# Eight fused stages: all weights sent for ahead of their stage, and the scan lane's work spread over three engines

### What does this kernel compute?

```
dt = clip(sigmoid(u @ dt_w.T + dt_b), 1e-4, 1)           # u: convolved rows, 256 channels
Bm, Cm = u @ B_w.T, u @ C_w.T                            # 16 states
dA = exp(clip(dt * A, -5, 5));  dB = dt * Bm * u
state = dA * state + dB + 1e-6                           # along the 256 rows
y = sum(state * Cm) + D * u;  y = (y * silu(z)) @ out_w.T
```

### What was edited?

Every stage's weights get a class with a `fetch`. Those of `l0a` to `l1a` have tiles that live until their last stage, or parts of a common tile `shared`; constants (masks, bf16 identity) are loaded once. The input comes in two pieces, and the fetches are issued in the load stage, or by SyncE inside an earlier stage's program; each stage waits for its weights only where it first uses them, with row statistics ahead of the wait. The last stage stores its rows in four pieces as they are done. `l1a`'s first two bond and damage buffers lie in `shared` as well, so the weights of `l1f`, which use the same part, are sent for behind its last batch. In `l1f` the gate transposes and bias products move from the end of a turn to its beginning.

In the scan stage the factor 0.5 of the step size goes into `w_bc`, `a_half` and `a_floor`, so one VectorE pass over dt remains; the skip product D*u is a TensorE product with a diagonal matrix into the PSUM sum; the split of B and C is done by ScalarE casts and by TensorE products with minus the identity, which subtract the part already cast from PSUM.

```diff
-def load_stage(nc, core, x):
+def load_stage(nc, core, x, early, wait_x):
...
+            eng.dma_start(core.X[:, 0:FIRST_ROWS, :], rows[:, 0:FIRST_ROWS, :]).then_inc(core.x_first, 16)
+            for weights in early[:1]:
+                weights.fetch(eng)
...
 # scan stage, SyncE
-                eng.wait_ge(weights_in, 16 * N_LOADS)
+                eng.dma_start(core.X[:, FIRST_ROWS:, :], rows_in[:, FIRST_ROWS:, :]).then_inc(core.x_rest, 16)
+                for later in early:
+                    later.fetch(eng)
 # scan stage, VectorE, step 6 of preparing a lane
-                        chain.link(eng.tensor_scalar(dt[n][:, :, :], dt[n][:, :, :], 0.5, 0.5, ALU.mult, ALU.add))
-                        chain.link(eng.tensor_scalar(dt[n][:, :, :], dt[n][:, :, :], 1e-4, 1.0, ALU.max, ALU.min))
-                        eng.tensor_tensor(dtu[n][:, :, :], dt[n][:, :, :], u_in[n][:, :, :], ALU.mult)
-                        eng.wait_ge(bc_in_psum, S.nth(i, n))
-                        chain.link(eng.tensor_copy(bc[n][:, :], pO[:, 0, :]))
-                        chain.link(eng.tensor_tensor(bc_rest[64:128, :], pO[64:128, 0, :], bc[n][64:128, :], ALU.subtract))
-                        chain.link(eng.tensor_copy(bc[n][64:128, :], bc_rest[64:128, :]))
-                        chain.link(eng.tensor_tensor(bc_rest[96:128, :], bc_rest[96:128, :], bc[n][96:128, :], ALU.subtract))
-                        chain.link(eng.tensor_copy(bc[n][96:128, :], bc_rest[96:128, :]))
-                        eng.sem_inc(lane_ready, 1)
+                        chain.link(eng.tensor_scalar(dt[n][:, :, :], dt[n][:, :, :], 2e-4 - 1.0, 1.0, ALU.max, ALU.min))
+                        eng.sem_inc(dt_ready, 1)
+                        eng.scalar_tensor_tensor(out=dtu[n][:, :, :], in0=dt[n][:, :, :], scalar=1.0, in1=u_in[n][:, :, :],
+                                                 op0=ALU.add, op1=ALU.mult)
 # VectorE, end of a lane
-                    for h in range(HALVES):
-                        ins = eng.scalar_tensor_tensor(out=y[n][:, h, :], in0=u_in[n][:, h, :], scalar=skip[:, h:h + 1],
-                                                       in1=pY[:, h, :], op0=ALU.mult, op1=ALU.add)
-                    chain.link(ins)
-                    eng.scalar_tensor_tensor(out=y[n][:, :, :], in0=y[n][:, :, :], scalar=0.5, in1=z_gate[n][:, :, :],
+                    eng.scalar_tensor_tensor(out=y[n][:, :, :], in0=pY[:, :, :], scalar=0.5, in1=z_gate[n][:, :, :],
 # TensorE
+                def less_hi(i, n):
+                    eng.wait_ge(hi_ready, S.nth(i, n))
+                    eng.matmul(pO[:, 0, :], minus_hi[:, :], bc[n][:, :], start=False, stop=True, skip_group_check=True)\
+                       .then_inc(mid_in_psum, 1)
+
+                def less_mid(i, n):
+                    eng.wait_ge(mid_ready, S.nth(i, n))
+                    eng.matmul(pO[:, 0, :], minus_mid[:, :], bc[n][:, :], start=False, stop=True, skip_group_check=True)\
+                       .then_inc(lo_in_psum, 1)
...
+                    if first == 0:
+                        eng.matmul(pY[:, half, :], skip_diag[:, half, :], u_in[n][:, half, :], start=True, stop=False)
...
+                        if w % U == 5:
+                            split(less_hi, i, w, last)
                         if w:
                             sum_states(i, w - 1)
...
+                        if w % U == 6:
+                            split(less_mid, i, w, last)
                         next_b(i, w, last)
 # ScalarE
+                        eng.wait_ge(bc_in_psum, S.nth(i, n))
+                        eng.copy(bc[n][:, :], pO[:, 0, :]).then_inc(hi_ready, 1)
...
+                def mid(i, n):
+                    eng.wait_ge(mid_in_psum, S.nth(i, n))
+                    eng.copy(bc[n][64:P, :], pO[64:P, 0, :]).then_inc(mid_ready, 1)
+
+                def lo(i, n):
+                    eng.wait_ge(lo_in_psum, S.nth(i, n))
+                    eng.copy(bc[n][96:P, :], pO[96:P, 0, :]).then_inc(bc_ready, 1)
...
+                        if rest and w % U == 6:
+                            lo(*owner)
                         if w + 1 < LANES * U:
-                            start_unit(i, w + 1)
+                            start_unit(i, w + 1, (lambda: mid(*owner)) if rest and w % U == 5 else None)
 # bond stage, SyncE, before the last turn's windows
+                eng.wait_ge(bond_used, S.turns * BATCHES + RING)
+                eng.wait_ge(dmg_used, S.turns * BATCHES + RING)
+                for later in early:
+                    later.fetch(eng)
                 load_windows(S.turns - 1)
 # dense stage, SyncE
+                for a, b in zip(cuts[:-1], cuts[1:]):
+                    eng.wait_ge(rows_done, b)
+                    eng.dma_start(rows[:, a * SEQ_TURNS:b * SEQ_TURNS, :], core.X[:, a * SEQ_TURNS:b * SEQ_TURNS, :])\
+                       .then_inc(stored, 16)
+                eng.wait_ge(stored, 16 * (len(cuts) - 1))
```

Where each set is sent for:

```
+FETCHED_IN = {"l0a": "load", "l0t": "load", "l0f": "load", "l1a": "load", "l1f": "l1a", "l2a": "l1f", "l2t0": "l1f",
+              "l2g0": "l2a", "l2t1": "l2a", "l2g1": "l2a", "l3f": "l2a", "l3a": "l2f"}
```

More of the change, by code:

```diff
@@ new lines, in __init__, with part @@
+        self.consts_in = ctx.enter_context(nc.semaphore("consts_in"))
+        self.zeroed = ctx.enter_context(nc.semaphore("zeroed"))
+    def part(self, first, shape):
+        size = 1
+        for n in shape:
+            size *= n
+        flat = self.shared[:, first:first + size]
+        if len(shape) == 1:
+            return flat
+        if len(shape) == 2:
+            return flat.rearrange("p (a b) -> p a b", a=shape[0])
+        return flat.rearrange("p (a b c) -> p a b c", a=shape[0], b=shape[1])
@@ new lines, with __init__, sb, late_stage @@
+class Weights:
+    def __init__(self, nc, ctx, core, name):
+        self.nc, self.ctx, self.core, self.name = nc, ctx, core, name
+        self.loaded = ctx.enter_context(nc.semaphore(f"{name}_weights_in"))
+    def sb(self, name, shape, dt=F32):
+        return self.ctx.enter_context(self.nc.sbuf_tensor(f"{self.name}_{name}", shape, dt))
+def late_stage(nc, core, weights):
+    with nc.Block() as block:
+        @block.sync
+        def _(eng):
+            for w in weights:
+                w.fetch(eng)
@@ new lines, with _ @@
+FIRST_ROWS = 4 * TILES
+def load_stage(nc, core, x, early, wait_x):
+    consts_in, zeroed = core.consts_in, core.zeroed
+    rows = x.rearrange("(n p) c -> p n c", p=P)
+    with nc.Block() as block:
+        @block.sync
+        def _(eng):
+            eng.dma_start(core.X[:, 0:FIRST_ROWS, :], rows[:, 0:FIRST_ROWS, :]).then_inc(core.x_first, 16)
+            for weights in early[:1]:
+                weights.fetch(eng)
+            eng.dma_start(core.mask[:, :], core.W["causal_mask"]).then_inc(consts_in, 16)
+            eng.dma_start(core.ident16[:, :], core.W["ident16"]).then_inc(consts_in, 16)
+            eng.dma_start(core.band[:, :], core.W["band_mask"]).then_inc(consts_in, 16)
+            if wait_x:
+                eng.dma_start(core.X[:, FIRST_ROWS:, :], rows[:, FIRST_ROWS:, :]).then_inc(core.x_rest, 16)
+                for weights in early[1:]:
+                    weights.fetch(eng)
+                eng.wait_ge(core.x_first, 16)
+                eng.wait_ge(core.x_rest, 16)
+                eng.wait_ge(consts_in, 48)
+        @block.gpsimd
+        def _(eng):
+            eng.memset(core.minus_half[:, :], -0.5).then_inc(zeroed, 1)
+            eng.memset(core.eps[:, :], EPS).then_inc(zeroed, 1)
+            eng.memset(core.e[:, :], 2.718281828459045).then_inc(zeroed, 1)
+            eng.memset(core.ident[:, :], 0.0).then_inc(zeroed, 1)
+            eng.wait_ge(zeroed, 4)
+            eng.affine_select(out=core.ident[:, :], in_=core.ident[:, :], compare_op=ALU.not_equal, fill=1.0,
+                              base=0, pattern=[[-1, P]], channel_multiplier=1).then_inc(zeroed, 1)
+            eng.wait_ge(zeroed, 5)
@@ L224, in _, with __init__, fetch, mamba_stage @@
                 eng.wait_ge(stored, 16)
-def mamba_stage(nc, core, W):
+class MambaWeights(Weights):
+    N = 10
+    def __init__(self, nc, ctx, core):
+        Weights.__init__(self, nc, ctx, core, "l0a")
+        self.w_in = self.sb("w_in", [P, 512])
+        self.w_conv = self.sb("w_conv", [P, 2, 4, 256])
+        self.w_dt = self.sb("w_dt", [P, 2, 256])
+        self.w_bc = self.sb("w_bc", [P, 2, P])
+        self.w_out = self.sb("w_out", [P, 2, P])
+        self.pick = self.sb("pick", [P, 32, P], BF16)
+        self.conv_b = self.sb("conv_b", [P, 2])
+        self.dt_b = self.sb("dt_b", [P, 2])
+        self.skip = self.sb("skip", [P, 2])
+        self.a_neg = self.sb("a_neg", [P, 2, 16])
+    def fetch(self, eng):
+        for dst, name in ((self.w_in, "in_proj"), (self.a_neg, "A_log"), (self.conv_b, "conv_b"), (self.dt_b, "dt_b"),
+                          (self.skip, "D"), (self.w_conv, "conv_w"), (self.w_dt, "dt_w"), (self.w_bc, "bc_w"),
```

(133 more changed lines are left out.)

646 lines of the change are left out of this document (358 added, 288 removed).

### What does the profiler show before the change?

One profiled execution on the slowest core, in us unless ns is written; L12 is line 12 of the kernel. 1 busy time (PEld: TensorE's weight loads), 2 busy tenths in 40 slices (PEclk: granted clock), 3 DMA queues, 4 the chain that ended last, 5 costly groups with the idle time before them and its releaser, 6 DMA issues. The chain is left out here.

```text
span 9038.9 us, 153236 instructions
## 1 busy us (share of the span) xinstructions
PE 7822.3 (87%) x53946; PEld 5545.3 (61%) x53946; DVE 6543.7 (72%) x12980; ACT 5590.6 (62%) x9939; POOL 1518.1 (17%) x1289
## 2 busy tenths in 40 slices
PE   6788777999897888888879999588888888889998
PEld 5666666666674544444457776466665666666666
DVE  7999999677566999999943333777764666666776
ACT  5777777788445888888824443255552555527885
POOL 0000000000121000100001111244440433310002
PEclk8889889999999999999989999799999999999999
DMA  1000000000000222222210000000000000000000
GB/s 32 0 0 0 0 0 0 2 0 0 10 0 17 77 77 77 81 81 82 86 62 0 0 0 2 7 1 0 0 0 11 0 0 0 0 4 6 0 0 22
DMA packets 54916, 166.39 MB, mean 18 GB/s; under 512 B 8362, under 2 KB 32000, under 8 KB 38016
## 3 DMA queue, kind: packets, MB, share of 16 engines
q1 hardware_dynamic: 54784, 164.65, 5.2%
HBM read 156.21 MB, written 8.42 MB: 18 GB/s over the span
## 5 line engine op out<-in xcount | busy, mean ns | idle before, releaser
L1990 ACT ACTIVATE l1a_bond<-l1a_bond,l1a_pos 128x512 f32<-128x512 f32 x1024 | 655.8, 718 | 139.7 <-DVE l1a_bond L1721 138.8
L857 ACT ACTIVATE l1f_hT<-l1f_pH,l1f_b 128x512 f32<-128x512 f32 x512 | 351.8, 687 | 503.9 <-PE l1f_pH L776 495.5
L395 DVE TENSOR_TENSOR_SCAN l0a_state<-l0a_decay,l0a_drive 128x1024 f32<-128x1024 f32 x256 | 584.3, 2282 | 34.0 <-ACT l0a_decay L581 34.0
L1721 DVE TENSOR_TENSOR l1a_bond<-l1a_a_bond,l1a_b_bond_in 128x2048 f32<-128x2048 f32 x256 | 585.0, 2285 | 22.6 <-DVE l1a_prod L1682 12.5
L711 DVE SCALAR_TENSOR_TENSOR l1f_r<-l1f_pY,l1f_gates,l1f_r 128x128 f32<-128x128 f32 x512 | 144.2, 345 | 622.6 <-PE l1f_pY L784 622.6
L2497 POOL TENSOR_TENSOR l2t_inv<-l2t_n,minus_half 128x16 f32<-128x16 f32 x128 | 420.0, 3281 | 1041.5 <-DVE l2t_n L2402 1041.2
L1725 DVE TENSOR_TENSOR l1a_dmg<-l1a_a_dmg,l1a_b_dmg 128x2048 f32<-128x2048 f32 x256 | 585.0, 2285 | 0.0
L1809 PEld LDWEIGHTS l1a_p<-l1a_prod,ident 128*128 128x128 f32 x4096 | 471.6, 193 | 165.0 <-DVE l1a_prod L1682 130.3
L494 PE MATMUL l0a_pY<-l0a_prod,ident 128*128 128x256 f32 x2048 | 563.7, 425 | 1.1 <-DVE l0a_prod L400 1.1
L1809 PE MATMUL l1a_p<-l1a_prod,ident 128*128 128x128 f32 x4096 | 489.4, 278 | 74.4 <-DVE l1a_prod L1682 70.0
L575 ACT ACTIVATE l0a_dta<-l0a_dt,l0a_floor,l0a_a_neg 128x255 f32<-128x255 f32 x1024 | 528.4, 590 | 3.6 <-DVEq L352 3.6
(11 more groups left out here) (475 smaller groups left out, 19188.4 us busy)
## 6 DMA issues: line engine op xcount, KB each, us to landing
l1a_window<-val_rows SPq DMA_DIRECT2D x128, 1024.0 KB, 4.7
val_rows<-l1a_val SPq DMA_DIRECT2D x32, 128.0 KB, 1.9
out<-rows SPq DMA_DIRECT2D x1, 4096.0 KB, 15.9
l1f_w<-L_ffn_W SPq DMA_DIRECT2D x1, 2048.0 KB
l2t_wqkv<-L_ffn_wqkv SPq DMA_DIRECT2D x2, 768.0 KB, 4.5
l0a_w_conv<-L_attn_conv_w SPq DMA_DIRECT2D x1, 1024.0 KB, 4.9
l0a_pick<-bc_pick SPq DMA_DIRECT2D x1, 1024.0 KB, 6.9
l0f_w<-L_ffn_w SPq DMA_DIRECT2D x1, 1024.0 KB, 6.6
```

The costliest lines, as they stand in the source:

```text
L395: chain.link(eng.tensor_tensor_scan(out=state[k][:, :, :].rearrange("p g s -> p (g s)"), data0=decay[k][:, :, :].rearrange("p g s -> p (g ...
L1721: eng.tensor_tensor(bond[b % RING][:, :, :, :], windows_of(a_bond, b), b_bond_in[:, half, :, :].unsqueeze(1).to_broadcast([P, BATCH, SEQS, ...
L1990: ins = eng.activation(bond[b % RING][:, j, :, :], bond[b % RING][:, j, :, :], ACT.Gelu, bias=pos[:, k:k + 1])
```

### How fast was the old version?

| what | value |
|---|---|
| median of 3 runs | 9041.93 us (9040.33 to 9042.94) |
| the profiled execution | 9040.63 us, span 9038.9 us |
| busy, share of the span | PE 87%, DVE 72%, ACT 62%, POOL 17% |
| granted TensorE clock, mean | 0.948 |
| scan on VectorE (`l0a_state`), whole stage | 256 x 2282 ns, 34.0 us idle before them, for `l0a_decay` |
| waits for weights: scan stage 8.8, `l0f` 13.2, `l2a` 18.3, `l2t` 13.0 (two) | us, beside those shown in rows below |
| last store, 4096 KB in one transfer | 15.9 us from issue to landing |
| `l1a`, tail of the last turn on VectorE | totals end at 4567.0 us, first window product at 4567.03, stage's last addition ends at 4611.9 |
| `l1f`, first VectorE operation | 4647.7 us |

### Did it help?

The edit saved 2.3% of the run time.

The kernel takes 8827.57 us (median of 4 runs, 8823.62 to 8832.70) against 9041.13 us for the kernel before in the same session: a ratio of 0.9765, 95% interval 0.9748 to 0.9782, or 213.6 us less. The forecast was 8812 us, between 8765 and 8865. The profiled execution has a span of 8821.8 us, 217.1 less than the 9038.9 of before.

The account below looks back on a forecast made before the run. It took VectorE to bind the scan stage (busy 1132 of 1200 us) and idle waits for weights to bind the stage ends; net gains of about 95 and 135 us gave 8812 us, between 8765 and 8865.

Parts of the forecast that it names:

- 3.2 us a lane, net about 95 us: Scan stage: work taken off VectorE saves 3.2 us a lane, 103 us over 32 lanes, net about 95 us.
- The two skip products: Scan stage: VectorE loses two products of 476 ns each per lane; TensorE was said to have time to spare.
- The casts go to and fro, 0.3 us a lane: Scan stage: casts pass between ScalarE and TensorE, some ahead of the lane's last unit; 0.3 us a lane taken off.
- The rival: Scan stage: three ScalarE-TensorE trips cost 8 us a lane, 256 us in all; kernel about 9065 us; slower given 0.03.
- Stage ends, "net about 135 us": Between stages: weight waits, short loads and most of the store go, less late or remaining loads; net about 135 us.
- 134 of waits: Between stages: the table's waits for weights, every engine idle, sum to 134 us with the input and go.
- 15 of short loads: Between stages: loads too short for the list, perhaps 15 us together by estimate, go as well.
- The input and the first weights: Program start: the 19.1 us input wait goes, but the first 2.8 MB of weights keep about 13 us.
- The 15 us by which the bond stage's sums were to start late: Bond stage's end: the expert stage's 4 MB, queued ahead of its last windows, delay the sums some 15 us.
- the 27.7 us: Ahead of the expert stage: the largest listed wait for weights, 27.7 us, with every engine said to be idle.
- The bond stage's own 17.5 us: Between stages: one of the listed waits for weights, 17.5 us with every engine said to be idle, counted as gain.
- Most of the 15.9 us: Program end: most of the 15.9 us store was to go.

### Why was the prediction right, and where its steps failed?

The time lay inside the range and 16 us over the forecast, in part by luck: the scan stage gained 13 us less than forecast, and the rest came out near its sum by terms that missed both ways. The measured outcome has two causes. The lane work taken off VectorE is worth 82 us of the 214: with that work alone put back, the kernel took 8912.65 us against 8827.57, and a lane of the scan stage 47.22 us against 44.58, in the mean of 31. The other 131 us were won at the starts of the stages and at the two ends of the program. With each stage's weights sent for by the stage itself, and nothing else changed, 55 of these came back as waits (8882.75 us); 25 at the program's start and 14 at its end are read from the two profiles; the other 38 no run has parted.

**Scan stage, "3.2 us a lane, net about 95 us": the direction held, the size missed.** Measured: 2.65 us a lane, 82 over 31 lanes. The step that failed is that every microsecond of VectorE's work counts, because it is busy 1132 of 1200 us, and that TensorE, busy 960, has time to spare for what it takes over. The two skip products (D*u, 0.95 us a lane) were counted in full and gave nothing. With them alone put back on VectorE the kernel took 8825.66 us and a lane 44.48 us, against 8827.57 and 44.58; in the steady lanes 44.94 against 45.23. On VectorE they stood in the stretch of a lane in which TensorE prepares the next one, from the normalisation of its rows to the scan just ahead of its pass over the step sizes. That stretch took 25.36 us with the skip products on VectorE and takes 25.64 with them on TensorE; the rest of the lane is 19.59 and 19.58. In one of these lanes TensorE works without a gap from 578.2 us to the spread of B, some 7 us; VectorE's next product needs that spread, and VectorE came 1.33 us too early. Work taken away there turned into a wait. That it is TensorE's own work which sets the pace there is read from such rows, and no run settles it. What did pay was the split of B and C and the pass over the step sizes, 47.23 - 44.48 = 2.75 us a lane; most of it lies in the rest of the lane, which was 21.97 us before. They were forecast at 2.27 by their durations, less 0.3 for the trips, and waits beside them went as well: without the skip move VectorE's idle time is 2.16 us a lane, against 2.69 before. TensorE's granted clock in the stage rose from 0.89 to 0.92 with the shorter lanes; whether that helped or only followed, no run parts.

**"The casts go to and fro, 0.3 us a lane": about right.** With the second and third parts of the split left out, one execution took 44.23 us a lane, 0.35 less (0.43 in the steady lanes). The rival, in which the same three trips cost 8 us a lane and the kernel 9065 us, did not come: the wait that they add on VectorE is 0.21 us ahead of one scan a lane. The longest wait for the decays, 1.08 us a lane, stands without the trips too, and was 1.07 before the change.

**Stage ends, "net about 135 us": the sum came out (131 by the medians, 135 in the profiled executions), but by terms that cancel.** The terms themselves, added as the forecast lists them, give about 145: 134 of waits, 15 of short loads and some 14 of the store, less 13 and 15, plus 10. Its premise that every engine stands idle through a wait for weights failed, as the third point shows.

- The input and the first weights were to save 15 us and saved 24.6. I had the 2.8 MB of weights cost 13 us behind the first rows; VectorE took its statistics of these rows at 8.4 us and was preparing the weights at 12.88 us already.
- The 15 us by which the bond stage's sums were to start late were 4.3 us, and only 1.4 at the stage's end. The expert stage's 4 MB were sent for from 4421.9 us on; the first window was there at 4441.6, when the totals had been ready since 4437.3. I had taken the 27.7 us that TensorE stood before the expert stage for the length of the load; the loads of the kernel before were issued from 4613.9 us on, and TensorE began at 4633.8. The timeline of VectorE in the changed kernel:

```profile
4436.77 0.55 DVE L1848 RECIPROCAL l1a_total<-l1a_total 128x64 f32<-128x64 f32 x1
4441.64 2.29 DVE L1856 TENSOR_TENSOR l1a_prod<-l1a_window,l1a_weight 128x2048 f32<-128x2048 f32 x1 [4.31 <-DMA l1a_window<-val_rows]
```

  From the end of the totals to the end of the stage's last addition it was 44.9 us before and is 46.3. That the 4 MB are the cause is shown by the kernel in which each stage sends for its own weights: there the first window product followed the totals at once, and the same stretch took 44.7 us. The expert stage then gained 30.6 us.
- The bond stage's own 17.5 us and the linear stage's 18.3 us were over-read. These are idle times of TensorE and of ScalarE, and they begin where that engine ran out of work in the stage before, while VectorE was still finishing it. VectorE's pause, from its last addition in one stage to its first row statistics in the next, was 13.1 and 8.1 us, and is 2.5 and 1.8. From the end of `l0f` to the first addition of `l1a` 6.4 us were gained, in the linear stage 6.2.
- The pause that is left still lowers TensorE's clock. In windows of 4 us at the start of the bond stage of the changed kernel (busy PE, PEld, DVE, ACT, POOL, then clock, DMA share, GB/s):

```profile
2701.00:2705.00 4.00, 0.18 (x1) 0.22 (x2) 1.93 (x13) 0.00 (x0) 1.21 (x2) 0.50 0.02 6
2705.00:2709.00 4.00, 4.00 (x12) 3.06 (x11) 0.00 (x0) 0.59 (x1) 0.00 (x0) 0.50 0.00 0
2709.00:2713.00 4.00, 3.21 (x5) 1.18 (x4) 0.69 (x1) 0.69 (x1) 0.00 (x0) 0.50 0.02 4
```

  The granted clock is 0.50, its lower level of 1.2 GHz, from 2697 us, behind the last products of `l0f`, to 2713, well into the work. The eight products with `l1a_mean_w` took 3.62 us, 2.82 before, and the next two pairs, of 512 columns, 2.08 and 1.91, 1.13 and 1.02 before: 2.6 us of what the shorter pause had won. The Trainium skill, "TensorE: Matmul & The Clock Gate", Part 1, has the array fall to half its pulses when it is idle; the traces agree, 0.50 in the pauses of both kernels (2821 to 2841 us before).
- The store: behind the last addition the kernel ran 17.5 us (9021.4 to 9038.9) and now runs 3.6. "Most of the 15.9 us" held, with 13.9.

The Trainium skill, "DMA: Bandwidth & Descriptors", Rules for kernel authors, says to issue a DMA early, compute, and wait on its semaphore late. The trace agrees: with the late wait but a late issue, VectorE stood 15.00 us for the expert weights; with both early issue and late wait, no load of weights ended a wait among the 200 longest.

### What carries over to other kernels?

Read an engine's mean busy share unit by unit before counting its work in full: in a loop of 47 us in which VectorE was 94% busy, 0.95 us of its work were worth nothing, as they stood in the 25 us stretch in which another engine's work, by the rows TensorE's, seems to set the pace, while the work taken out of the rest of the loop was won in full. A wait before a stage is an engine's idle time and not the length of a load; what sending for the load earlier gained here was nearer the pause of the engine that finishes the stage before (6.4 us gained, a pause of 13.1 and a wait of 17.5). A load may stand ahead of others on a queue if what they feed has other work first: 4 MB ahead of the bond stage's last windows cost 1.4 us at that stage's end.

### What did the runs show of the hardware?

The bond stage, whose steady turns have the same work in all eight kernels run here, took between 1785.7 and 1795.5 us in their profiled executions (last addition of `l0f` to last of `l1a`), and the order is that of TensorE's mean granted clock over the stage: 0.95 in the three of up to 1790.0 us, 0.94 in those of 1791.6 to 1793.4, 0.93 in 1794.9 and 1795.5. A single execution is uncertain by some 10 us for that alone. It is the largest part of why one execution with the skip products back on VectorE read 8841.04 us and four of the same kernel 8825.66 in the median: 9.5 us lay in that stage between the two profiled executions. The 4.3 us that the bond stage itself gained by the change are less than this.

That 0.95 us of VectorE work a lane could go without the lane getting shorter was not expected of an engine that is 94% busy.
